# A CIN recommender tower on eight cores: the block diagonal of x0 made by another engine

## The edit

x0_diag is written by VectorE in one multiplication for each tile (x0_t broadcast over the examples, times the mask broadcast over the columns), at chunk 6 of the tile itself. Before, ScalarE wrote it in eight activations for each group, one for each example, spread over the chunks of the group. The semaphore s_diag now counts tiles.

```diff
+DIAG_C = 6
@@ x0t_out
-                    wait(act, s_diag, BATCH_T * (g - 1))
+                    wait(act, s_diag, FIRST[g - 1])
@@ ScalarE
-            def diagonal(g, batch):
-                if batch == 0:
-                    act.wait_ge(s_x0t, g + 1)
-                    if g >= 2:
-                        act.wait_ge(s_p, FIRST[g - 1])
-                t = GROUP_TILES[g]
-                act.activation(x0_diag[:, g % 2, 0:t, :, batch], x0_t[:, g % 2, 0:t, :], ACT.Copy,
-                               scale=mask_sb[:, batch:batch + 1]).then_inc(s_diag, 1)
...
-                    if GROUP_TILES[g] == 1:
-                        if sg < BATCH_T:
-                            diagonal(g, sg)
-                    elif sg % 2 == 1 and sg // 2 < BATCH_T:
-                        diagonal(g, sg // 2)
@@ products
-                pe.wait_ge(s_diag, BATCH_T * (g + 1))
+                pe.wait_ge(s_diag, tile + 1)
@@ products_last
-                pe.wait_ge(s_diag, BATCH_T * (g + 1))
+                pe.wait_ge(s_diag, TILES)
@@ VectorE
+            def diagonal(tile):
+                g = GROUP_OF[tile]
+                dve.wait_ge(s_x0t, g + 1)
+                if g >= 2:
+                    dve.wait_ge(s_p, FIRST[g - 1])
+                fields = x0_t[:, g % 2, tile - FIRST[g], :].rearrange("p (i b) -> p i b", b=1)
+                batch = mask_sb[:, :].rearrange("p (i b) -> p i b", i=1)
+                dve.tensor_tensor(x0_diag[:, g % 2, tile - FIRST[g], :, :],
+                                  fields.broadcast_to([PART, COLS, BATCH_T]),
+                                  batch.broadcast_to([PART, COLS, BATCH_T]), ALU.mult).then_inc(s_diag, 1)
...
                     if c == 0 and tile:
                         join(tile - 1)
+                    if c == DIAG_C:
+                        diagonal(tile)
```

More of the change, by code:

```diff
@@ L542, in _ @@
             for tile in range(TILES):
-                g = GROUP_OF[tile]
                 for c in range(CHUNKS):
-                    at, sg = CHUNKS * tile + c, (tile - FIRST[g]) * CHUNKS + c
+                    at = CHUNKS * tile + c
                     for h, slots in SLOTS:
```

## The program it belongs to

```python
# e: 39 embeddings of 16 numbers for each of 1024 examples; three CIN layers of 128 maps
x0 = xk = e
for w, b in layers:                       # w: (39, fields of xk, 128)
    out = einsum('bid,bjd,ijs->bsd', x0, xk, w) + b[None, :, None]
    outs.append(out); xk = out
z = sum(concatenate(outs[1:], axis=1), axis=-1)      # over the 16 dimensions
h = relu(concatenate([z, dense_ctx], axis=1) @ W_top1 + b_top1)
h = relu(h @ W_top2 + b_top2)
y = h @ W_top3
```

## Baseline

| | before |
|---|---|
| time, median of 3 runs (lowest to highest) | 237.63 us (235.86 to 238.97) |
| profiled execution: its own time, span of its slowest core | 236.64 us, 234.8 us |
| spans of the eight cores | 227.6 to 234.8 us |
| busy: PE, VectorE (DVE), ScalarE (ACT), GpSimd (POOL) | 190.0, 162.0, 140.5, 144.9 us |
| ScalarE on x0_diag (line 464) | 56 activations, 26.3 us |
| chain that ended last, by engine | DMA 26%, SP's DMA issue 19%, PE 17%, issue 16%, GpSimd 12%, VectorE 7%, ScalarE 0% |

### One profiled run, no edit

The page is one execution under the profiler, slowest core; times in us unless marked ns, Lnnn a source line. Parts: engine busy times, 40 slices in busy tenths (PEclk is TensorE's granted clock), DMA queues, the critical chain, the costliest instruction groups (busy, mean ns, idle before and its releaser), DMA issues.

```text
span 234.8 us, 3196 instructions; the slowest of 8 cores (227.6 to 234.8 us)
## 1 busy us (share of the span) xinstructions
PE 190.0 (81%) x861; PEld 151.3 (64%) x861; DVE 162.0 (69%) x440; ACT 140.5 (60%) x468; POOL 144.9 (62%) x146
## 2 busy tenths in 40 slices
PE   7191697879660999266799998899979999998996
PEld 3091676657450887154587785678846788886995
DVE  1252296997621996080999999999889999898001
ACT  2232297577330876080887888687967799984102
POOL 2878238898970198820489899988755884873000
PEclk9978577999886599958799999999999999999899
DMA  5776022118952352231113100111100000000000
GB/s 121 172 170 174 20 74 81 47 29 190 228 125 73 85 182 38 77 81 75 40 78 82 60 4 3 35 76 79 78 1 3 1 0 0 1 4 0 0 3 0
DMA packets 13078, 15.21 MB, mean 65 GB/s; under 512 B 2394, under 2 KB 10253, under 8 KB 13060
## 3 DMA queue, kind: packets, MB, share of 16 engines
q1 hardware_dynamic: 10482, 14.02, 20.4%
q0 software_dynamic: 1408, 0.34, 3.1%
q10 hardware_dynamic: 1170, 0.64, 1.0%
HBM read 14.43 MB, written 0.57 MB: 64 GB/s over the span
## 4 chain that ended last, share of the span: by engine, by line
DMA 26%; SPq 19%; PE 17%; issue 16%; POOL 12%; DVE 7%; POOLq 0%; ACT 0%; DVEq 0%
DMA x_shift<-x_dram 17%; SPq L361 14%; POOL act_part L384 9%; DMA x_dram<-emb 5%; PE sh_ps L683 4%; DMA w_raw<-w0ab 3%; DVE dve_part L848 3%; PE t_ps L599 3%; PE t_ps L601 3%; PE t_ps L600 3%; POOL emb L374 3%; SPq L339 2%; SPq L325 2%; DVE pair L792 1%; SPq L335 1%
## 5 line engine op out<-in xcount | busy, mean ns | idle before, releaser
L384 POOL TENSOR_TENSOR act_part<-act_part 128x256 f32<-128x256 f32 (+1 forms) x75 | 79.5, 1060 | 42.1 <-DVE act_part L854 29.7
L489 ACT ACTIVATE act_part<-t_ps,x_t 128x128 f32<-128x128 f32 x320 | 90.9, 375 | 9.6 <-PE t_ps L601 8.0
L599 PE MATMUL t_ps<-w_hi,x_hi 128*128 128x512 f32 (+1 forms) x160 | 72.3, 452 | 26.8 <-DVE dve_part L848 24.3
L848 DVE SCALAR_TENSOR_TENSOR dve_part<-t_ps,x_t,dve_part 128x128 f32<-128x128 f32 x272 | 76.5, 342 | 5.4 <-PE t_ps L601 3.7
L600 PE MATMUL t_ps<-w_lo,x_hi 128*128 128x512 f32 (+1 forms) x160 | 65.1, 407 | 0.0
L601 PE MATMUL t_ps<-w_hi,x_lo 128*128 128x512 f32 (+1 forms) x160 | 64.9, 406 | 0.0
L599 PEld LDWEIGHTS t_ps<-w_hi,x_hi 128*128 128x128 f32 x160 | 32.3, 202 | 40.1 <-DVE dve_part L848 30.1
L374 POOL DMA_INDIRECT emb<-table,idx x44 | 46.6, 1060 | 14.6 <-issue 10.7
L471 ACT ACTIVATE pair_hi<-pair 117x384 fp32r<-117x384 f32 (+3 forms) x39 | 19.9, 513 | 52.4 <-DVE pair L792 44.9
L792 DVE TENSOR_TENSOR pair<-x_rep,x_shift 117x384 f32<-117x384 f32 (+2 forms) x32 | 27.8, 869 | 28.2 <-DMA x_shift<-x_dram 28.2
L601 PEld LDWEIGHTS t_ps<-w_hi,x_lo 128*128 128x128 f32 x160 | 32.1, 201 | 7.0
(11 more groups left out here) (87 smaller groups left out, 161.0 us busy)
## 6 DMA issues: line engine op xcount, KB each, us to landing
x_shift<-x_dram SPq DMA_DIRECT2D x4, 877.5 KB
p_sb<-L_rec_w SPq DMA_DIRECT2D x3, 512.0 KB
x_shift<-x_dram SPq DMA_DIRECT2D x4, 351.0 KB
wt_sb<-W_top SPq DMA_DIRECT2D x2, 512.0 KB
w_raw<-w0ab SPq DMA_DIRECT2D x1, 819.0 KB
emb<-table,idx POOLq DMA_INDIRECT x44
x_rep<-x_dram SPq DMA_DIRECT2D x4, 175.5 KB
x_shift<-x_dram SPq DMA_DIRECT2D x1, 658.1 KB
```

Source lines behind the costliest of these rows:

```text
L384: pool.tensor_tensor(u[:, to:to + count, :], u[:, to:to + count, :], u[:, of:of + count, :], ALU.add).then_inc(s_sum, 1)
L489: ins = act.activation(act_part[:, tile % 2, PER * ACT_CHUNKS.index(c) + w, :], t_ps[:, (CHUNKS * tile + c) % BANKS, w * MAPS:(w + 1) * MAPS],
L599: pe.matmul(dst, hi, w1_hi[:, cols], start=True, stop=False)
L848: dve.scalar_tensor_tensor(out=acc, in0=src, scalar=x0, in1=other, op0=ALU.mult, op1=ALU.add).then_inc(s_acc, 1)
```

## Expected

Three engines were taken to set the pace in turns, VectorE first, with transfer waits between. VectorE's paid work of 4.9 us less 0.7 us given back made +4.2 us: 241.8 us, between 237.3 and 246.0.

## Timing with the edit

Slower: a run takes 1.9% more time than it did.

The kernel takes 242.09 us after the change (median of 10 runs, 240.5 to 243.55) against 237.72 us before (10 runs, 235.56 to 238.97): a ratio of 1.0186, 95% interval 1.0127 to 1.0245. It is slower by 4.4 us, clear of the noise, though by less than 2%. In the execution profiled after the change the kernel took 239.75 us, with a span of 237.9 us on its slowest core; before they were 236.64 and 234.8 us. In some executions single cores ran at a mean clock near 0.8 and took longer; they are left out of every comparison by core.

A forecast was written before the change was run, and what follows sets the result against it.

The forecast's parts named there:

- ScalarE's relief is worth little: ScalarE, 8 activations a group removed: banks and rounded pairs freed sooner, small share of the waits, 0.7 us given back.
- The price, 0.65 us for a product: VectorE's product of 320 elements a tile: 0.65 us, scaled from 384-element operations in SBUF; some 10 us for 16 tiles.
- Two broadcast reads cost no extra: VectorE's new product: both reads are broadcast, as one already is in the pair product; no extra price expected.
- From 75 to 90 us the work is paid in full: VectorE, 14.3 us busy of 15: new products here count in full, among about 7.5 paid tiles costing 4.9 us.
- From 111 to 150 and 171 to 195 us it is paid in full: VectorE full or nearly so: new products here count in full, among about 7.5 paid tiles costing 4.9 us.
- In the last stretch it is hidden behind TensorE: Last stretch, PE busy 11.0 of 11 us: VectorE's new work there is hidden and adds nothing.
- The strongest way to the other side: Relief of ScalarE's hold on tiles 0, 1 and GpSimd's reduction outweighs VectorE's work: 232 us; faster by over 2%: 0.08.

## Looking back

### Why the prediction was right, and where it was not

The forecast was 241.8 us, by 4.9 us of VectorE work paid and 0.7 us given back; 242.09 us was measured. The main cause is as it said: VectorE's added time. With VectorE's 16 products added to the kernel before, and nothing taken off ScalarE, the profiled cores lost 3.8 us, in the same stretches as with the change (4.0 us); over 10 executions the spans of the cores grew by 3.1 us on average, against 3.2 to 3.5 us with the change. With ScalarE's activations taken away and nothing put on VectorE, the spans shrank by 0.6 us.

The steps one by one:

- **ScalarE's relief is worth little.** Right. It was taken as 0.7 us given back. ScalarE lost 14.4 us of busy time on the slowest core. The kernel in which nobody makes the block diagonal was 0.6 us shorter on the mean of the cores (two standard errors: 0.4), at a ratio of 0.9919 (0.9846 to 0.9993).
- **The price, 0.65 us for a product.** The mean came out at 0.72 us, but no product is typical. Most take 0.48 us (median 488 ns), and those that meet a GpSimd addition in SBUF take up to 1.58 us. The pair product of 384 elements from which the price was scaled has a median of 598 ns and a mean of 833 ns before the change, and its mean carried the same blocks: of the 21 on the slowest core, 11 start while a GpSimd addition runs, end 0.41 to 0.43 us behind it and take 0.60 to 1.69 us, and the other 10 take 0.54 to 0.56 us. So scaling the mean came near the right sum, but the forecast did not see why. With the mask read from PSUM all 16 took 471 to 479 ns, and the loss on the mean of the cores was 1.8 us in place of 3.2 to 3.5 (ratio 1.0111 in place of 1.0186). The Trainium skill ("SBUF — State Buffer", section "Who interferes with whom") says that a VectorE instruction with two inputs in SBUF contends with a GpSimd instruction that reads SBUF, one with a single SBUF input does not, and the later one stands still until the other ends. The trace agrees: the product that started 0.26 us into a 1.48 us addition took 1.56 us, and beside an equally long one, with a single SBUF input, 0.47 us.
- **Two broadcast reads cost no extra.** Right: 0.48 us at best for 320 elements, against 0.545 us for the fastest pair product of 384.
- **From 75 to 90 us the work is paid in full, as VectorE is 95% busy.** Wrong. To the transfer of group 4 the cores took 109.1 us before and after, on average; with VectorE making only groups 0 to 2 and 6, nothing was lost up to group 5 either (+0.3 and -0.3 us). Up to there the chain runs through the transfers' queue: one issue of a late weight load took 28 us, and group 4's store and loads stand behind it. The chain of the kernel before, in this stretch (start, us, what):

```profile
51.79 28.02 SPq L361
...
83.76 4.95 DMA x_dram<-emb
...
90.23 20.97 DMA x_shift<-x_dram
```

  A full engine isn't the limit where the next stage starts with a transfer that doesn't wait for its latest work. The same chain after the change has 27.85 us and 20.91 us there.
- **From 111 to 150 and 171 to 195 us it is paid in full.** Right in the place, not in the size: tiles 4 to 12 were given 6 x 0.65 = 3.9 us, and the stretches up to tile 12 grew by 0.3 + 2.2 + 0.5 = 3.0 us, of which the last 0.5 us appears also in the kernel without any block diagonal. The products of tiles 6 to 8 sum to 3.48 us on the slowest core and those of tiles 9 to 11 to 2.54 us. VectorE's busy time grew by 7.8 us for 11.5 us of products, as neighbouring operations overlap and some others became shorter, and part of the work was hidden: before, VectorE stood 1.66 us for a transfer in front of group 6's third pair product, and after the change that wait is gone. With VectorE making only groups 3 to 5 the loss was 2.9 us.
- **In the last stretch it is hidden behind TensorE.** Right up to tile 14 (+0.2 us), wrong behind it. There VectorE accumulates and sums tile 15 in series, the product of tile 15 (1.02 us) stands in that series, and the stretch grew by 0.8 us. With that one product moved ahead, into tile 14, the stretch was 4.5 us in place of 5.5, though the kernel as a whole was not measurably shorter than with the change (3.4 us over the kernel before, in place of 3.2 to 3.5).
- **The strongest way to the other side**, that ScalarE's relief frees tiles 0 and 1 and the reduction, didn't come about: GpSimd's wait for ScalarE fell only from 6.0 to 3.9 us, and with ScalarE's activations gone and no product on VectorE the whole gain was 0.6 us.

So that the total agreed to 0.3 us is partly luck. By stretches, the forecast paid 0.9 us at 75 to 90 us and 3.9 us for tiles 4 to 12, where 0.1 and 3.0 us were measured, and nothing behind tile 14, where 0.8 us was. By causes, it took 4.9 us for VectorE's work, which alone cost 3.1 us on the mean of the cores, and 0.7 us for the relief, which gave 0.6; the two measured effects make 2.5 us, and the change cost 3.2 to 3.5 us on the mean of the cores and 4.4 us in the time of the slowest. The difference between 2.5 us and the change's own loss stays open.

### What to carry to other kernels

Moving work from an engine with room to one that sets the pace costs its time even when the new form does it in a third of the instructions; here 14.4 us of busy time on one engine were cheaper than 7.8 us on the other. Before work is called paid or hidden, follow the chain through the stretch: here more work on VectorE, 95% busy from 75 to 90 us, cost nothing by 109 us, and the same engine, 84% busy from 195 to 206 us, had a serial tail behind that, in which each operation counted. On VectorE, look at the smallest, median and largest duration of an operation and not at its mean; where they differ threefold, look at what GpSimd does at that moment, and whether one input can come from PSUM.

### What was not expected of the hardware

- A VectorE multiplication with one input in PSUM and one in SBUF is no slower than with both in SBUF: 471 to 479 ns against 477 ns at best, for 128 x 320 in float32.
- A VectorE product with both inputs in SBUF that starts while a GpSimd addition runs ends 0.34 to 0.36 us behind that addition: 57 of 57 on the eight cores after the change, with durations from 0.52 to 1.58 us. The other 71 take less than 0.5 us. Tiles 8 and 11 take 1.56 to 1.58 us on every core.
- One issue of a transfer on SP's queue took 28 us in both kernels, with 0.3 to 0.8 us for those around it; it took 27 to 29 us on every core of every kernel that was profiled here.
